# Splitting the deferred tail of each head in two: local attention's value matmul one head late, its normalisation two heads late

## The chip, the cores and the metric

The kernel runs on the 8 cores of one Trainium2 chip. Each core computes its own half of one of four sequences; the cores exchange nothing. The metric is the device time of one execution in microseconds (us), that of the slowest core.

## The reference

The model is one attention layer with a layer norm behind it, then a two-layer block of local attention and a gated feed-forward network, and a last layer norm. What matters here is the local attention of the two-layer block (8 heads of 64, windows of 512):

```python
sim = jnp.einsum('bhwid,bhwjd->bhwij', bq, bk)      # bq scaled by 8
mask = (i < j) | (i > j + WINDOW) | (j == -1)
sim = jnp.where(mask, -jnp.finfo(sim.dtype).max, sim)
attn = jax.nn.softmax(sim, axis=-1)
out = jnp.einsum('bhwij,bhwjd->bhwid', attn, bv)
...
x = x + o @ wo
```

A query attends to the keys of the 512 positions before it and to itself.

## The kernel before

The program is a list of steps for five engines, written by one Python pass. `Sched.step` puts a step at the end of its engine's queue and works out its waits from the resources that it reads and writes: a step waits for the last writer of what it reads, and for the last writer and all readers of what it writes. Each engine runs its steps in the order in which the pass made them. So the order of the calls in the Python text is the order of each queue; nothing reorders it.

The local attention of a layer is `em_innerB1`. It runs over tiles of three blocks of 128 queries (the last tile has two; layer 0 has 23 blocks, so 8 tiles, layer 1 has 17, so 6 tiles), and in a tile over 8 heads. Scores are kept transposed, keys on the partitions. For head h the steps are:

- **qk(h)**, PE, line 1388: seven matmuls of a key block against the tile's queries into PSUM banks 0 to 6 (six matmuls for a tile of two blocks). It writes all seven banks, so it waits for the masks and exponentials of head h-1.
- **m(h)**, DVE, lines 1412 and 1415: adds the triangular masks in PSUM, two instructions for each query block.
- **exp(h)**, ACT, line 1444: seven exponentials from the banks into one of two buffers `B_ex`, by the head's parity.
- **av(h)**, PE, line 1467: fifteen matmuls (ten in a tile of two blocks) of the value blocks, each with a column of ones, against `B_ex`, into bank 7 (`psAVb`). Partitions 0 to 63 get the unnormalised output, partition 64 the sum.
- **f1(h)**, ACT, line 1482: copies bank 7's output to `B_aodd`.
- **f2a(h)** and **f2(h)**, DVE, lines 1488 and 1497: the sum into `rowt`, and its reciprocal.
- **f3(h)**, PE, line 1504: a matmul against ones spreads the reciprocal over the partitions, into bank 7 again. It therefore waits for f2, f1 and f2a.
- **f4(h)**, DVE, line 1514: multiplies `B_aodd` by bank 7.
- **mv(h)**, SP queue, line 338 (the DMA helper): moves `B_aodd` to the head's place in `B_ab`.

The steps av to mv of head h are made by one closure, called after exp(h+1) has been put in its queue. So PE's queue is qk(h), av(h-1), f3(h-1), qk(h+1); ACT's is exp(h), f1(h-1); DVE's is m(h), f2a(h-1), f2(h-1), f4(h-1). After head 7 the last closure is called. Then the tile's output projection (line 1537) uses all eight banks and line 1554 adds them to the residual. A barrier ends the layer's local attention.

Of the kernel before, what the change touches and what calls it, by code (L numbers as in the profile page):

```python
# [242 lines left out]
class Build:  # L243
# [1096 lines left out]
    def em_innerB1(self, l, es_kqv):  # L1340
# [12 lines left out]
        for p in range(4):  # L1353
            for hf in range(2):
# [12 lines left out]

        qts = [(QB + 3 * i, min(3, 16 - (QB + 3 * i)))
               for i in range(-(-qbs // 3))]
        pend1 = [None]  # L1370
        for (qb0, nqb) in qts:
            qtw = nqb * 128
            for h in range(IH):
                p, hh = h // 2, h % 2
                epar = h % 2
                expbi = expbi2[epar]
# [75 lines left out]
                              [(self.bank_res(i), "r") for i in range(7)],  # L1452
                       tag=f"B1e{l}.{h}.{qb0}")

                if pend1[0] is not None:
                    pend1[0]()

                def mkfin(qb0=qb0, nqb=nqb, h=h, p=p, hh=hh, qtw=qtw,
                          l=l, epar=epar, expbi=expbi):
                    def do():  # L1460
                        def emav(eng, d):
                            ii = None
                            for i in range(nqb):
                                for si in range(5):
                                    s_ = i + si
                                    ktc = (qb0 + i - 4 + si) - KB
                                    ii = eng.matmul(
                                        self.psAVb[0:65, i * 128:
                                                   (i + 1) * 128],
                                        V1t[:, ktc * 520 + h * 65:  # L1470
                                            ktc * 520 + h * 65 + 65],
                                        expbi[:, s_ * 384 + i * 128:
                                              s_ * 384 + (i + 1) * 128],
                                        start=(si == 0), stop=(si == 4))
                            return ii
                        S.step("tensor", emav,
                               reads=[("exi", epar), "V1t"],
                               writes=[self.bank_res(7)],
                               tag=f"B1av{l}.{h}.{qb0}")

                        def emf1(eng, d):
                            return eng.copy(out=aodd[0:64, 0:qtw],
                                            in_=self.psAVb[0:64, 0:qtw])
                        S.step("scalar", emf1, reads=[self.bank_res(7)],
                               writes=["aodd"], tag=f"B1f1{l}.{h}.{qb0}")

                        def emf2a(eng, d):
                            return eng.tensor_scalar_max(
                                out=self.rowt[64:65, 0:qtw],
                                in0=self.psAVb[64:65, 0:qtw],  # L1490
                                scalar1=1e-35)
                        S.step("vector", emf2a, reads=[self.bank_res(7)],
                               writes=["rowt", (self.bank_res(7), "r")],
                               tag=f"B1f2a{l}.{h}.{qb0}")

                        def emf2(eng, d):
                            return eng.reciprocal(  # L1497
                                out=self.rowt[64:65, 0:qtw],
                                in_=self.rowt[64:65, 0:qtw])
                        S.step("vector", emf2, reads=["rowt"],  # L1500
                               writes=["rowt"], tag=f"B1f2{l}.{h}.{qb0}")

                        def emf3(eng, d):
                            return eng.matmul(self.psAVb[:, 0:qtw],  # L1504
                                              self.onesPf[64:65, 0:128],
                                              self.rowt[64:65, 0:qtw],
                                              start=True, stop=True)
                        S.step("tensor", emf3,
                               reads=["rowt", "consts", self.bank_res(7)],
                               writes=[self.bank_res(7)],  # L1510
                               tag=f"B1f3{l}.{h}.{qb0}")

                        def emf4(eng, d):
                            return eng.tensor_mul(
                                out=aodd[0:64, 0:qtw],
                                in0=aodd[0:64, 0:qtw],
                                in1=self.psAVb[0:64, 0:qtw])
                        S.step("vector", emf4,
                               reads=[self.bank_res(7), "aodd"],
                               writes=["aodd", (self.bank_res(7), "r")],  # L1520
                               tag=f"B1f4{l}.{h}.{qb0}")
                        rows = (slice(0, 64) if hh == 0 else
                                slice(64, 128))
                        self.dma("sync", ab1[p][rows, 0:qtw],
                                 aodd[0:64, 0:qtw], ["aodd"],
                                 [("ab1", p, hh)], tag=f"B1mv{l}.{h}.{qb0}")
                    return do
                pend1[0] = mkfin()
            if pend1[0] is not None:
                pend1[0]()  # L1530
                pend1[0] = None
            tr0 = qb0 * 128
            for c in range(8):
                def emo(eng, d, c=c, qtw=qtw):
# [426 lines left out]
```

How the kernel before makes its waits and increments, by code:

```python
                def _(eng):  # L221
                    for (waits, emit, n_dma, tag, sk) in steps:
                        for dk, dc in waits.items():
                            eng.wait_ge(sems[dk], dc)
                        if emit is None:
                            continue
                        ctr = [0]
                        def d(instr, sk=sk):
                            ctr[0] += 1
                            return instr.then_inc(sems[sk], 16)
                        last = emit(eng, d)
                        if n_dma:
                            assert ctr[0] == n_dma, (tag, ctr[0], n_dma)
                        else:
                            assert last is not None, (tag,)
                            last.then_inc(sems[ename], 1)
# [1647 lines left out]
        def em(eng, d):  # L1885
            for e in ("gpsimd", "sync", "scalar", "vector"):
                for i in range(NPOOL):
                    if counts.get((e, i)):
                        eng.wait_ge(sems[(e, i)], counts[(e, i)])
            return eng.nop()
```

## Time and profile before

| | us |
|---|---|
| median of the two runs | 10557.92 |
| the runs | 10556.84 and 10559.01 |
| the profiled execution | 10531.72 |
| its span on the slowest core (core 2) | 10530.2 |

Over the span PE is busy 53%, DVE 33%, ACT 20%. The page takes an execution apart: busy time by engine, the span in 40 slices, the chain of work that ended last, the costliest groups of instructions. In a group's row stand the line, the engine, what it writes and reads, its count, its busy time and mean duration, then how long that engine had been idle ahead of these instructions and which engine's work ended the idle time. The local attention lies in two stretches of the span, from about 5719 us on for layer 0 and up to about 9151 us for layer 1.

### The profile page before, as it was taken

The numbers are of one execution on the slowest core, as the hardware profiler recorded it, in microseconds if no ns is written. First come the engines' busy times: TensorE is split into PE (matmuls) and PEld (weight loads), VectorE is DVE, ScalarE is ACT, GpSimd is POOL, SyncE is SP. The second block draws the span as 40 slices with busy tenths as digits, with TensorE's granted clock in tenths as the row PEclk, the third lists the DMA queues.
The fourth block names the chain that finished last, engine by engine and source line by source line (L and its number), as shares of the span: only waits on it lengthen the run. The fifth ranks groups of instructions, "written<-read, shape, count | busy, mean of one in ns | idle before, by whom it ended". The sixth has DMA issues, their size and how long they took to land.

```text
span 10530.2 us, 61827 instructions; the slowest of 8 cores (10490.8 to 10530.2 us)
## 1 busy us (share of the span) xinstructions
PE 5571.8 (53%) x16734; PEld 1865.7 (18%) x16902; DVE 3442.3 (33%) x5564; ACT 2075.5 (20%) x2668; POOL 220.1 (2%) x414
## 2 busy tenths in 40 slices
PE   5544556575776758823344553355564345435552
PEld 2211111111111111101011331122221113212220
DVE  1304333333322322223344554322223345432223
ACT  1002223232433424411011221000001002200000
POOL 1110000000000000000000000000000000000000
PEclk8775555555555555555556555677885565567785
DMA  3321000000000000020000000111100000011112
GB/s 102 94 64 32 23 18 7 23 2 24 4 9 19 1 27 1 1 72 15 20 0 17 5 5 4 34 36 30 26 17 2 17 17 5 6 34 36 30 26 64
DMA packets 210194, 256.00 MB, mean 24 GB/s; under 512 B 49388, under 2 KB 154612, under 8 KB 208840
## 3 DMA queue, kind: packets, MB, share of 16 engines
q1 hardware_dynamic: 179112, 147.67, 5.6%
q0 software_dynamic: 30752, 104.36, 3.4%
q8 instruction: 155, 2.54, 0.1%
q14 instruction: 175, 1.43, 0.0%
HBM read 215.74 MB, written 27.26 MB: 23 GB/s over the span
## 4 chain that ended last, share of the span: by engine, by line
PE 48%; DVE 24%; DMA 12%; issue 7%; ACT 6%; SPq 1%; DVEq 1%; POOL 1%; another core or an unknown queue 0%; ACTq 0%; POOLq 0%
PE psQK L818 8%; PE psAVa L887 4%; DMA F_wst<-w 4%; PE psAVb L887 4%; PE psQK L1745 4%; DVE rowt L930 4%; PE psQK L1760 3%; PE psQK L1797 3%; DVE rb_scr L1242 3%; PE psQK L1205 3%; DVE rowt L1497 3%; DMA A_xqs<-xq 3%; PE psQK L659 2%; PE psAVa L936 2%; ACT A_expb L863 2%
## 5 line engine op out<-in xcount | busy, mean ns | idle before, releaser
L818 PE MATMUL psQK<-A_qh,A_K 64*128 64x512 bf16 x2240 | 1022.2, 621 | 270.6 <-DVE rb_scr L1079 215.1
L863 ACT ACTIVATE A_expb<-psQK,okbandc 128x1536 bf16<-128x1536 f32 (+2 forms) x592 | 834.5, 1413 | 1039.9 <-PE psQK L818 596.4
L1745 PE MATMUL psQK<-F_h,F_w1a 128*128 128x512 bf16 (+3 forms) x1731 | 474.1, 424 | 846.1 <-DVE F_h L1783 408.8
L843 DVE TENSOR_TENSOR psQK<-psQK,mtri1c 128x512 f32<-128x512 f32 x448 | 290.7, 695 | 1230.1 <-PE psQK L818 1230.1
L887 PE MATMUL psAVa<-A_expb,A_V 128*65 128x512 bf16 x1120 | 554.3, 628 | 252.9 <-ACT A_expb L863 184.0
L887 PE MATMUL psAVb<-A_expb,A_V 128*65 128x512 bf16 x1120 | 555.4, 629 | 108.2 <-ACT A_expb L863 107.3
L1205 PE MATMUL psQK<-B_ct,B_wqk 128*128 128x512 bf16 (+2 forms) x751 | 307.9, 585 | 484.8 <-DVE B_ct L378 477.7
L1773 ACT ACTIVATE F_gl<-psQK,F_bg 128x512 bf16<-128x512 f32 (+2 forms) x220 | 146.5, 666 | 1927.6 <-PE psQK L1760 1331.0
L863 ACT ACTIVATE A_expb<-psQK,zcol 128x1536 bf16<-128x1536 f32 (+1 forms) x240 | 333.3, 1398 | 743.5 <-PE psQK L818 409.5
L936 PE MATMUL psAVa<-rowt,onesPf 1*128 1x512 f32 x224 | 228.5, 1121 | 417.6 <-DVE rowt L930 417.6
L1242 DVE RECIPROCAL rb_scr<-rb_scr 2x512 f32<-2x512 f32 (+2 forms) x96 | 295.1, 3074 | 457.8 <-ACT rb_scr L1233 457.8
L1760 PE MATMUL psQK<-F_h,F_w1g 128*128 128x512 bf16 (+3 forms) x1727 | 419.8, 387 | 2.2 <-issue 0.7
L659 PE MATMUL psQK<-A_xbr,A_wb 128*128 128x512 bf16 x941 | 268.2, 452 | 267.4 <-DVE A_xbr L635 205.9
L1504 PE MATMUL psAVb<-rowt,onesPf 1*128 1x384 f32 (+1 forms) x224 | 173.8, 877 | 406.3 <-DVE rowt L1497 406.3
L1783 DVE SCALAR_TENSOR_TENSOR F_h<-psQK,F_ba,F_gl 128x512 bf16<-128x512 f32 (+2 forms) x220 | 159.1, 723 | 694.3 <-ACT F_gl L1773 686.2
L818 PEld LDWEIGHTS psQK<-A_qh,A_K 64*128 64x128 bf16 x2240 | 189.8, 119 | 1083.7 <-issue 1083.7
L1745 PEld LDWEIGHTS psQK<-F_h,F_w1a 128*128 128x128 bf16 (+1 forms) x1760 | 185.9, 108 | 1093.9 <-issue 942.4
L930 DVE RECIPROCAL rowt<-rowt 1x512 f32<-1x512 f32 x112 | 374.5, 3344 | 11.5
L1797 PE MATMUL psQK<-F_h,F_w 128*128 128x512 bf16 (+2 forms) x1291 | 303.6, 385 | 89.6 <-DVE F_h L1783 87.5
L1217 ACT CAST vb_scr<-psQK 128x512 bf16<-128x512 f32 (+2 forms) x96 | 52.9, 551 | 1456.5 <-PE psQK L1205 1432.6
L843 DVE TENSOR_TENSOR psQK<-psQK,mtri2c 128x512 f32<-128x512 f32 x256 | 165.3, 694 | 475.8 <-PE psQK L818 475.8
L1497 DVE RECIPROCAL rowt<-rowt 1x384 f32<-1x384 f32 (+1 forms) x112 | 272.1, 2430 | 11.5
(215 smaller groups left out, 5990.3 us busy)
## 6 DMA issues: line engine op xcount, KB each, us to landing
F_wst<-w SPq DMA_DIRECT2D x672, 64.0 KB, 2.0
A_xs<-xk POOLq DMA_DIRECT2D x128, 256.0 KB, 5.0
A_xqs<-xq POOLq DMA_DIRECT2D x98, 256.0 KB, 3.0
F_wst<-w SPq DMA_DIRECT2D x42, 512.0 KB, 3.6
A_xs<-xq POOLq DMA_DIRECT2D x56, 256.0 KB, 5.3
xpos<-rb_scr POOLq DMA_DIRECT2D x32, 256.0 KB, 3.0
x_own<-xpos SPq DMA_DIRECT2D x16, 512.0 KB, 6.0
B_wst<-wqkv SPq DMA_DIRECT2D x32, 256.0 KB, 2.7
```

The lines of the kernel that those rows point to most:

```text
L659: ii = eng.matmul(self.bank(c % 4), wb[dc][:, c * 128:(c + 1) * 128], xbr[dc][:, 0:512], start=(dc == 0), stop=(dc == 7))
L818: ii = eng.matmul(self.psQK[:, (base + i) * 512: (base + i + 1) * 512], Kt[hp][64 * side:64 * side + 64, kt * 128:(kt + 1) * 128], qh[hp][ ...
L843: return eng.tensor_tensor(out=self.psQK[:, (base + i) * 512: (base + i + 1) * 512], in0=self.psQK[:, (base + i) * 512: (base + i + 1) * 512],
L863: ii = eng.activation(out=expb[par][:, a * 512:bnd * 512], in_=self.psQK[:, (base + a) * 512: (base + bnd) * 512], func=AF.Exp, scale=0.12 ...
L887: ii = eng.matmul(ps[0:65, :], Vt[:, kt * 1040 + (2 * hp + side) * 65: kt * 1040 + (2 * hp + side) * 65 + 65], expb[par][:, i * 512: (i + ...
L930: return eng.reciprocal(out=self.rowt[64:65, :], in_=self.rowt[64:65, :])
L1205: ii = eng.matmul(self.bank(bk)[:, 0:tw], wqk[dc][:, p * 128:(p + 1) * 128], ct[dc][:, 0:tw], start=(dc == 0), stop=(dc == 7))
L1242: return eng.reciprocal(out=self.rb[0:2, 0:tw], in_=self.rb[0:2, 0:tw])
L1497: return eng.reciprocal(out=self.rowt[64:65, 0:qtw], in_=self.rowt[64:65, 0:qtw])
L1745: ii = eng.matmul(self.bank(bka)[0:cw, 0:tw], w1a[dc][:, ci * 128:ci * 128 + cw], hbuf[dc][:, hofs:hofs + tw], start=(dc == 0), stop=(dc = ...
L1760: ii = eng.matmul(self.bank(bkg)[0:cw, 0:tw], w1g[dc][:, ci * 128:ci * 128 + cw], hbuf[dc][:, hofs:hofs + tw], start=(dc == 0), stop=(dc = ...
L1797: ii = eng.matmul(self.bank(c)[:, 0:tw], w2q[ci][0:cw, c * 128:(c + 1) * 128], h2q[ci][0:cw, 0:tw], start=(ci == 0), stop=(ci == len(quart ...
```

## The change

The closure is split in two. `mkav` makes av alone, `mkfin` the rest (f1 to mv). Two lists hold what has been put off. In each head's turn, after exp(k) is in its queue, the ending of head k-2 is put in the queues first, if two are waiting, and then av(k-1). After head 7 the loop at the end of the tile puts out the ending of head 6, then av(7), then the ending of head 7. Everything else, the instructions' shapes and the buffers included, is as it was.

```diff
--- before.py
+++ after.py
@@ -1367,7 +1367,7 @@
 
         qts = [(QB + 3 * i, min(3, 16 - (QB + 3 * i)))
                for i in range(-(-qbs // 3))]
-        pend1 = [None]
+        avq, finq = [], []
         for (qb0, nqb) in qts:
             qtw = nqb * 128
             for h in range(IH):
@@ -1452,11 +1452,13 @@
                               [(self.bank_res(i), "r") for i in range(7)],
                        tag=f"B1e{l}.{h}.{qb0}")
 
-                if pend1[0] is not None:
-                    pend1[0]()
-
-                def mkfin(qb0=qb0, nqb=nqb, h=h, p=p, hh=hh, qtw=qtw,
-                          l=l, epar=epar, expbi=expbi):
+                if len(finq) == 2:
+                    finq.pop(0)()
+                if avq:
+                    avq.pop(0)()
+
+                def mkav(qb0=qb0, nqb=nqb, h=h, l=l, epar=epar,
+                         expbi=expbi):
                     def do():
                         def emav(eng, d):
                             ii = None
@@ -1477,7 +1479,10 @@
                                reads=[("exi", epar), "V1t"],
                                writes=[self.bank_res(7)],
                                tag=f"B1av{l}.{h}.{qb0}")
-
+                    return do
+
+                def mkfin(qb0=qb0, nqb=nqb, h=h, p=p, hh=hh, qtw=qtw, l=l):
+                    def do():
                         def emf1(eng, d):
                             return eng.copy(out=aodd[0:64, 0:qtw],
                                             in_=self.psAVb[0:64, 0:qtw])
@@ -1525,10 +1530,15 @@
                                  aodd[0:64, 0:qtw], ["aodd"],
                                  [("ab1", p, hh)], tag=f"B1mv{l}.{h}.{qb0}")
                     return do
-                pend1[0] = mkfin()
-            if pend1[0] is not None:
-                pend1[0]()
-                pend1[0] = None
+                avq.append(mkav())
+                finq.append(mkfin())
+            while finq or avq:
+                if len(finq) == 2:
+                    finq.pop(0)()
+                elif avq:
+                    avq.pop(0)()
+                else:
+                    finq.pop(0)()
             tr0 = qb0 * 128
             for c in range(8):
                 def emo(eng, d, c=c, qtw=qtw):
```

## Rows read from the trace of the kernel before

**Rows 1.** Page, costliest groups: what, count | busy, mean ns | idle before, releaser
```profile
L1504 PE MATMUL psAVb<-rowt,onesPf 1*128 1x384 f32 (+1 forms) x224 | 173.8, 877 | 406.3 <-DVE rowt L1497 406.3
```

**Rows 2.** Instructions of line 1504: duration ns min/median/max, first and last start, forms
```profile
L1504 PE MATMUL psAVb<-rowt,onesPf x224: 626/842/976, 5746.8 to 9141.9; 1*128 1x384 f32 x96, 1*128 1x256 f32 x16
```

**Rows 3.** Timeline, one wide round: start us, duration us, engine, line, operation, count, [idle]
```profile
6031.84 1.67 PE L1388 MATMUL psQK<-B_Q,B_K 64*128 64x128 bf16 x6
...
6033.54 1.57 PEld L1467 LDWEIGHTS psAVb<-B_ex,B_V 128*65 128x65 bf16 x15 [0.30 <-issue]
6033.54 1.81 PE L1467 MATMUL psAVb<-B_ex,B_V 128*65 128x128 bf16 x15
...
6034.72 0.29 DVE L1415 TENSOR_TENSOR psAVa<-psAVa,mULb 128x128 f32<-128x128 f32 x1
...
6035.53 0.56 DVE L1488 TENSOR_SCALAR rowt<-psAVb 1x384 f32<-1x384 f32 x1 [0.52 <-PE psAVb L1467]
...
6036.19 2.54 DVE L1497 RECIPROCAL rowt<-rowt 1x384 f32<-1x384 f32 x1
6037.58 0.40 ACT L1444 ACTIVATE B_ex<-psAVa,bias_own 128x128 bf16<-128x128 f32 x1
6037.83 0.48 ACT L1482 CAST B_aodd<-psAVb 64x384 bf16<-64x384 f32 x1
...
6039.09 1.61 PE L1504 MATMUL psAVb<-rowt,onesPf 1*128 1x384 f32 x2 [3.74 <-DVE rowt L1497]
...
6040.64 1.67 PE L1388 MATMUL psQK<-B_Q,B_K 64*128 64x128 bf16 x6
6040.88 0.55 DVE L1514 TENSOR_TENSOR B_aodd<-B_aodd,psAVb 64x384 bf16<-64x384 bf16 x1 [2.15 <-PE psAVb L1504]
```

**Rows 4.** Timeline, the end of a wide tile (qk(7), f4(6), av(7))
```profile
6049.44 1.67 PE L1388 MATMUL psQK<-B_Q,B_K 64*128 64x128 bf16 x6
...
6058.48 0.55 DVE L1514 TENSOR_TENSOR B_aodd<-B_aodd,psAVb 64x384 bf16<-64x384 bf16 x1 [2.15 <-PE psAVb L1504]
...
6059.28 1.78 PE L1467 MATMUL psAVb<-B_ex,B_V 128*65 128x128 bf16 x15 [0.97 <-DVE B_aodd L1514]
```

**Rows 5.** Timeline, the start of the next tile (qk(0), last of exp(0), qk(1))
```profile
6076.56 0.92 PE L1388 MATMUL psQK<-B_Q,B_K 64*128 64x128 bf16 x6 [0.26 <-DVE x_own L1554]
...
6081.45 0.40 ACT L1444 ACTIVATE B_ex<-psAVa,bias_own 128x128 bf16<-128x128 f32 x1
...
6082.10 1.65 PE L1388 MATMUL psQK<-B_Q,B_K 64*128 64x128 bf16 x6 [4.57 <-ACT B_ex L1444]
```

**Rows 6.** Timeline of single engines, narrow tile: one round, then the tile's end
```profile
9097.67 1.24 PE L1388 MATMUL psQK<-B_Q,B_K 64*128 64x128 bf16 x6
...
9100.12 2.09 ACT L1444 ACTIVATE B_ex<-psQK,bias_own 128x128 bf16<-128x128 f32 x6 [4.07 <-PE psAVb L1467]
9102.07 0.37 ACT L1482 CAST B_aodd<-psAVb 64x256 bf16<-64x256 f32 x1
...
9129.86 1.24 PE L1388 MATMUL psQK<-B_Q,B_K 64*128 64x128 bf16 x6
9131.03 1.27 PE L1467 MATMUL psAVb<-B_ex,B_V 128*65 128x128 bf16 x10
9135.11 1.19 PE L1504 MATMUL psAVb<-rowt,onesPf 1*128 1x256 f32 x2 [2.81 <-DVE rowt L1497]
...
9136.48 0.41 DVE L1514 TENSOR_TENSOR B_aodd<-B_aodd,psAVb 64x256 bf16<-64x256 bf16 x1 [1.72 <-PE psAVb L1504]
...
9137.14 1.25 PE L1467 MATMUL psAVb<-B_ex,B_V 128*65 128x128 bf16 x10 [0.84 <-DVE B_aodd L1514]
```

**Rows 7.** Transfers into B_ab (line 338): us from issue to landing
```profile
DMA to landing us min/median/max: 1.7/1.8/3.6
```

**Rows 8.** Stretches (projection, rounds): us, busy of five engines, PE clock, DMA, GB/s
```profile
6069.56:6076.50 6.94, 6.73 (x32) 3.48 (x32) 3.92 (x8) 0.00 (x0) 0.00 (x0) 0.80 0.00 0
6084.00:6137.00 53.00, 30.52 (x148) 17.44 (x147) 29.76 (x55) 18.59 (x48) 0.00 (x0) 0.50 0.02 5
```

## The prediction

> **What bounds the kernel now.** I read the page first, then the instructions of the lines that the diff moves, with their forms and counts, then the timeline of a few rounds, and last the granted clock of single stretches. In the inner attention stage (the loop that the diff touches) no engine is full: the heads follow one another in a chain, and the page's group for the broadcast matmul of line 1504 shows PE idle 406.3 us ahead of it, all of that for the reciprocal of line 1497 [rows 1]. Its instructions come in two sizes, 1x384 and 1x256, 96 and 16 matmul pairs, so 112 heads: 12 tiles of three query blocks and 2 tiles of two, eight heads each [rows 2].
>
> I call the steps of head h qk(h) (line 1388), m(h) (the masks, 1412 and 1415), exp(h) (1444), av(h) (1467), and of its ending f1 (copy on ACT, 1482), f2a (1488), f2 (reciprocal, 1497), f3 (1504), f4 (1514) and mv (the store, line 338). One round of a wide tile runs from qk at 6031.84 to the next qk at 6040.64, so 8.80 us [rows 3]. The reader should see three things in it. PE goes qk, av, then nothing until f3 at 6039.09. What ends that idle time is DVE: f2a at 6035.53, right behind av, and f2 for 2.54 us. Beside it ACT runs exp(h) and only then f1, from 6037.83 to 6038.31, so f1 is over before f2 is (6038.73). The round is qk, av, f2a, f2, f3 in one chain; masks, exponentials, f1, f4 and the store lie beside it.
>
> **The change part by part.** Nothing is added or removed: the same 112 times the same instructions, in another order on each queue. Where PE had qk(k), av(k-1), f3(k-1), it gets qk(k), f3(k-2), av(k-1). ACT gets exp(k), f1(k-2), and DVE gets m(k), f2a(k-2), f2(k-2), f4(k-2). av(k-2) now ends before qk(k) starts, so f2a(k-2) and f1(k-2) have their data a round early. But their place in their queues is still behind m(k) and exp(k), and these still wait for qk(k). So f3(k-2) can't start soon after qk(k).
>
> *When f3 starts.* By ACT: f1 ends at 6038.31, 6.47 us after its round's qk [rows 3]; that path (qk, masks, exp, f1) has nothing of av in it and stays as it is. f3 writes the bank that f1 reads, so it waits for f1. From ACT's end to PE's start the nearest row has 0.25 us (exp ends at 6081.85, qk starts at 6082.10 [rows 5]), and from the reciprocal's end to f3 it is 0.36 us [rows 3]. I take 0.30, which gives qk + 6.77; the ends are 6.72 and 6.87 (0.40). By DVE: the last mask ends at 6035.01, f2a starts there, f2 0.66 later, takes 2.54, and f3 follows after 0.36: qk + 6.73. Both ways say the same, so f3 moves only from qk + 7.25 to qk + 6.77.
>
> What the rows say of a queue's order carries this: in the round shown, f1 has its data when av ends at 6035.35 and still starts at 6037.83, directly behind the last exponential [rows 3]. The Trainium skill says so as a rule too (TensorE: Matmul & The Clock Gate, section "Architectural detail: the array is 16× 32×32, not 1× 128×128"): the Scalar and Vector engines are strict FIFO, and only TensorE lets some weight loads go ahead. By the rule and the row the sum is the one below; without them, if f1 and f2a could run as soon as av is done, it would be that of the first rival.
>
> *What follows f3.* av(k-1) writes bank 7, which f4(k-2) reads, and now stands directly behind f3(k-2). So f4 comes onto the path: f3 to f4 takes 1.79 us (6039.09 to 6040.88 [rows 3]) and f4 to av 0.80 (6058.48 to 6059.28, the tile's end, the one place where av now stands directly behind f3 and f4 [rows 4]). Before, qk of the next head lay between them and hid f4 entirely; that cover is gone. Then av itself, which lay beside f1 and the exponentials, precedes qk(k+1) on PE: 1.70 us, as qk to av takes for as many columns (6031.84 to 6033.54), with 1.57 (its weight loads) and 1.81 (av's whole duration) as ends [rows 3]. qk(k+1) waits for nothing else: exp(k) is over before f1(k-2).
>
> A steady round is then 6.77 + 1.79 + 0.80 + 1.70 = 11.06 us instead of 8.80: +2.26. PE's stall for the reciprocal does not vanish; it becomes a stall for f1 and f2 of an older head, and a second one for f4 stands behind it.
>
> *A wide tile.* Head 0 is as before. Round 1 (qk(1) to qk(2)) has no ending in it any more: it is as long as qk, masks and exp, 6.14 + 0.25 = 6.39 instead of 8.80, so -2.41. Rounds 2 to 6 are steady: 5 x 2.26 = +11.30. From qk(7) to av(7) it took 9.84 (6049.44 to 6059.28 [rows 4]); now it is 6.77 + 1.79 + 0.80 to av(6), 5.55 from av(6) to f3(6) (as 6033.54 to 6039.09) and 2.59 to av(7), together 17.50: +7.66. From av(7) to the output projection and the next tile nothing changes. Sum +16.55, times 12: +198.6.
>
> *A narrow tile.* The mean round is (9129.86 - 9097.67) / 5 = 6.44 [rows 6]. f1 ends 4.77 after qk, f3 at 5.07; f3 to f4 1.37, f4 to av 0.66, av to qk 1.17: 8.27, so +1.83 in 5 rounds. Round 1 is 4.54 + 0.25 = 4.79, so -1.65. From qk(7) to av(7) 7.28 becomes 5.07 + 2.03 + 4.08 + 2.03 = 13.21: +5.93. Sum +13.43, times 2: +26.9.
>
> *Edits at nothing.* The store mv now leaves the SP queue about two rounds later for each head, and f1(k-2) waits for mv(k-3), which shares the buffer. It lands 1.7 to 3.6 us after its issue [rows 7]; f4(k-3) ends about 1.95 us before qk(k) (0.25 ahead of av, 1.70 ahead of qk), so the store is down at most 2 us after qk(k), and f1 wants it at 5.99. It would cost only from about 4 us more. The exponentials' two buffers: av(k-2), the last reader, stands ahead of qk(k) on PE, so exp(k) waits for nothing new. The rowt row is free likewise.
>
> The sum is +225 us. With the low ends (6.72 and 1.57, the narrow tiles in proportion) a wide tile gives 5 x 2.08 + 7.61 - 2.41 = +15.6 and the whole some 212; with the high ones (6.87 and 1.81) 5 x 2.47 + 7.76 - 2.41 = +17.7, in all some 242. Against the profiled execution's own 10531.7 us this gives 10757. That execution is 26 us under the median of the runs, 10557.9; on the median it gives 10783.
>
> **The rivals.** *The endings get off the path.* If f3(k-2) found f1 and f2 done when qk(k) is over, rounds would be as long as qk, masks and exp: 6.39 in six rounds (-2.41 each) and +2.59 at the drain (1.70 + 2.59 + 8.14 - 9.84), so -11.9 for a wide tile, some -7.9 for a narrow one, in all about -158: 10400 us, not slower. It decides where f3 starts: 4.51 us after qk is the break-even (8.80 - 1.79 - 0.80 - 1.70). For it speaks that the data are a round old; against it the place of f1 behind exp [rows 3]. Chance 0.05.
>
> *The clock rises.* The rounds run at a granted clock of 0.50, the lower level of 1.2 GHz [rows 8]. Where PE has the upper level, qk takes 0.92 instead of 1.67 [rows 3, 5]. With the same share off f3 and av (0.72 and 0.75) a steady round would be 11.06 - 2.22 = 8.84 and round 1 5.64, and from qk(7) to the end of the tile 4.4 us would go: -3.16 + 0.20 + 7.66 - 4.41, some +0.3 a tile, no change: 10562. But PE does the same matmuls in a longer round with longer gaps, so I see no reason for a rise. Chance 0.05.
>
> *The clock falls where it is high.* The projection that ends a tile runs at 0.80 [rows 8], and the qk behind it in 0.92 us [rows 5]. At 0.50 the projection would take 6.94 x 0.80 / 0.50 = 11.1 us, 4.2 more, and qk 0.75 more: 4.9 in 14 tiles, +69, in all 10852. Against it: the work just ahead of the projection, av(6), f3(6), av(7), f3(7), stands as before. The Trainium skill has the lower level as TensorE's default, which activity releases (same page, section "What's actually happening"); by it the rounds, which get less dense, stay low, and this rival has only the projection and the qk behind it to lose. Chance 0.05.
>
> **How the numbers follow.** The forecast has 0.85, the rivals 0.05 each. 2% is 211 us here, about what a measurement of this kernel can tell from no change. The forecast's +225 (2.1%) lies only just above: with its own range, 212 to 242, and some 26 us between executions, I put 0.63 of its 0.85 above 2% and 0.22 within. Slower is 0.63 + 0.05 = 0.68; within 2% is 0.22 + 0.05 + 0.04 = 0.31; 0.01 of the first rival is for faster by over 2%. The likeliest case's own range is 10744 to 10826 (10770 to 10800 and 26 us either way); taking in the falling clock above and a margin of some 10 us below, it is 10735 to 10855, which leaves out the first two rivals.
>
> **What would show it.** Right: in the timeline of a wide tile a steady round of 11 us; PE in the order qk, f3, av with an idle stretch of some 5 us ahead of f3 that f1 (ACT, line 1482) or the reciprocal ends, and one of about 1 us ahead of av that f4 ends; f1 still directly behind the last exponential; a first round of 6.4 us. The total of PE's waits for f4 grows from the 14 tile ends to nearly every head. Wrong: rounds at 6.4 or 8.8 us, f1 starting ahead of exp, PE's clock above 0.5 within rounds, or ACT waiting for the store.

## The result and the profile after

The changed kernel is slower: a median of 10791.71 us (11 runs) against 10554.51 us (10 runs), a ratio of 1.0235 with a 95% interval of 1.0211 to 1.0260. Two of the ten runs of before, 10678.93 and 10682.66 us, were slow ones, over 1.5% above the fastest, and the ratio leaves them out. The forecast was 10783.

The page of the changed kernel (its slowest core, core 5), the same group as [rows 1]: what, count | busy, mean ns | idle before, releaser. The lines have moved: f1 is 1487, f2 1502, f3 1509, f4 1519, av 1469, the output projection 1547.

```profile
L1509 PE MATMUL psAVb<-rowt,onesPf 1*128 1x384 f32 (+1 forms) x224 | 173.8, 877 | 506.3 <-ACT B_aodd L1487 394.5
```

PE's idle time ahead of f3 has grown from 406.3 us to 506.3, and most of it no longer ends with the reciprocal but with ACT's copy f1. The table of waits of the same core (engine, what it writes and line, what it waited for: us in total, times, longest) has the rest, and of before, on core 2, the last row has its counterpart:

```profile
PE psAVb L1509 <- ACT B_aodd L1487: 394.5, 82, 5.2
...
PE psAVb L1509 <- DVE rowt L1502: 111.8, 30, 5.3
...
PE psAVb L1469 <- DVE B_aodd L1519: 94.1, 98, 1.3
```

```profile
PE psAVb L1467 <- DVE B_aodd L1514: 13.8, 14, 1.1
```

av now waits for f4 98 times, seven heads in each of 14 tiles, 94.1 us in all; before it did so 14 times, at the tile ends, 13.8 us in all. One steady round of a wide tile, in order of time on core 2 (start us, duration us, engine, line, operation, count, [idle]), to be laid beside [rows 3]:

```profile
6040.01 1.67 PE L1388 MATMUL psQK<-B_Q,B_K 64*128 64x128 bf16 x6
...
6042.90 0.29 DVE L1415 TENSOR_TENSOR psAVa<-psAVa,mULb 128x128 f32<-128x128 f32 x1
6043.22 0.56 DVE L1493 TENSOR_SCALAR rowt<-psAVb 1x384 f32<-1x384 f32 x1
6043.39 0.73 ACT L1444 ACTIVATE B_ex<-psQK,bias_halo 128x128 bf16<-128x128 f32 x2 [7.97 <-DVE psAVa L1415]
6043.88 2.54 DVE L1502 RECIPROCAL rowt<-rowt 1x384 f32<-1x384 f32 x1
...
6045.76 0.40 ACT L1444 ACTIVATE B_ex<-psAVa,bias_own 128x128 bf16<-128x128 f32 x1
6046.01 0.48 ACT L1487 CAST B_aodd<-psAVb 64x384 bf16<-64x384 f32 x1
...
6046.78 1.61 PE L1509 MATMUL psAVb<-rowt,onesPf 1*128 1x384 f32 x2 [4.99 <-ACT B_aodd L1487]
6048.57 0.55 DVE L1519 TENSOR_TENSOR B_aodd<-B_aodd,psAVb 64x384 bf16<-64x384 bf16 x1 [2.15 <-PE psAVb L1509]
...
6049.37 1.78 PE L1469 MATMUL psAVb<-B_ex,B_V 128*65 128x128 bf16 x15 [0.98 <-DVE B_aodd L1519]
...
6051.09 1.67 PE L1388 MATMUL psQK<-B_Q,B_K 64*128 64x128 bf16 x6
```

A round is 11.08 us, not 8.80. The row to dwell on is ACT's at 6043.39: ACT had been idle for 7.97 us, and f1's data, which the av of the round before had finished at 6040.08 (start 6038.30 and 1.78 us), lay ready for 5.9 us. f1 still ran only at 6046.01, behind the exponentials, because it stands behind them in ACT's queue. f2a on DVE ran at 6043.22, behind the masks, for the same reason. f3 then starts 6.77 us after qk, and f4 and av follow it one by one; PE does nothing else until av.

Where the whole time went can be read from the lines of qk and of the residual addition: the first start of the one and the last start of the other bound each layer's local attention. On core 2 the two stages took 676.3 and 505.6 us before, 808.5 and 603.9 after: 1181.9 against 1412.4, so +230.5; core by core it is 225 to 231. The medians lie 237 us apart; the few us of difference are within the spread of the other stages (last section).

### The profile page after: what moved, and what is told of

Its sections match the earlier page's. It is cut to its first block, busy times and chain, and to the rows that moved or that the text cites. A ratio compares the mean times of both kernels' runs of the same rounds, so it can differ in the third digit from the quotient of the medians.

```text
span 10804.5 us, 61883 instructions; the slowest of 8 cores (10725.8 to 10804.5 us)
## 1 busy us (share of the span) xinstructions
PE 5672.1 (52%) x16902; PEld 1884.3 (17%) x16902; DVE 3442.7 (32%) x5564; ACT 2077.0 (19%) x2668; POOL 219.3 (2%) x414
## 4 chain that ended last, share of the span: by engine, by line
PE 48%; DVE 22%; DMA 12%; ACT 8%; issue 7%; SPq 1%; DVEq 1%; POOL 1%; ACTq 0%; POOLq 0%
PE psQK L818 8%; PE psAVa L887 4%; PE psQK L1755 4%; DMA F_wst<-w 4%; PE psAVb L887 4%; PE psQK L1770 4%; DVE rowt L930 3%; PE psQK L1807 3%; PE psQK L1205 3%; DVE rb_scr L1242 3%; ACT B_ex L1444 3%; DMA A_xqs<-xq 3%; PE psQK L659 2%; PE psAVa L936 2%; ACT A_expb L863 2%
## 5 line engine op out<-in xcount | busy, mean ns | idle before, releaser
L1755 PE MATMUL psQK<-F_h,F_w1a 128*128 128x512 bf16 (+2 forms) x1760 | 497.8, 437 | 833.4 <-DVE F_h L1793 406.8
L1770 PE MATMUL psQK<-F_h,F_w1g 128*128 128x512 bf16 (+2 forms) x1760 | 452.5, 407 | 0.0
L1509 PE MATMUL psAVb<-rowt,onesPf 1*128 1x384 f32 (+1 forms) x224 | 173.8, 877 | 506.3 <-ACT B_aodd L1487 394.5
L1807 PE MATMUL psQK<-F_h,F_w 128*128 128x512 bf16 (+2 forms) x1320 | 329.4, 406 | 86.1 <-DVE F_h L1793 86.1
L1444 ACT ACTIVATE B_ex<-psQK,bias_own 128x384 bf16<-128x384 f32 (+2 forms) x464 | 191.9, 509 | 492.1 <-DVE psAVa L1415 388.8
```

Source lines behind the costliest of these rows:

```text
L1444: ii = eng.activation(out=expbi[:, s_ * 384 + lo:s_ * 384 + hi], in_=src, func=AF.Exp, scale=8.0, bias=col[:])
L1755: ii = eng.matmul(self.bank(bka)[0:cw, 0:tw], w1a[dc][:, ci * 128:ci * 128 + cw], hbuf[dc][:, hofs:hofs + tw], start=(dc == 0), stop=(dc = ...
L1770: ii = eng.matmul(self.bank(bkg)[0:cw, 0:tw], w1g[dc][:, ci * 128:ci * 128 + cw], hbuf[dc][:, hofs:hofs + tw], start=(dc == 0), stop=(dc = ...
L1807: ii = eng.matmul(self.bank(c)[:, 0:tw], w2q[ci][0:cw, c * 128:(c + 1) * 128], h2q[ci][0:cw, 0:tw], start=(ci == 0), stop=(ci == len(quart ...
```

## Experiments: which wait holds f3

The theory of the prediction is **two locks**, a lock being a wait that is by itself enough to hold a step back: f3(k-2) is held by f1 behind exp(k) on ACT and, nearly as long, also by f2 behind m(k) on DVE; and on top of that f4 is no longer hidden. The rivals are each of the two alone, PE's own order, and f4 still hidden. The stage figures below are the two stages' sum as above, on one core of each run; of before it is 1182, of the changed kernel 1412.

### f1 alone moved ahead of the exponentials

```diff
+                if len(finq) == 2:
+                    for part in ('f1',):
+                        finq[0][part]()
+
                 def emm(eng, d, nqb=nqb):
...
                 if len(finq) == 2:
-                    finq.pop(0)()
+                    fin = finq.pop(0)
+                    for part in ('f2', 'f34'):
+                        fin[part]()
                 if avq:
```

(The ending is split into the functions f1, f2 and f34; m and exp follow where the first lines stand.)

> The changed kernel, with one step moved: f1(k-2), the copy on ACT, stands ahead of exp(k) instead of behind it. The theory of two locks says that f3(k-2) is held twice, by f1 behind exp(k) (qk + 6.77 us) and by f2 behind m(k) (qk + 6.73). Taking away one lock then gives next to nothing: steady rounds of 11.0 us, the whole still some +230 us over the kernel before (10785), and PE's idle time ahead of f3 put down to the reciprocal in place of ACT's copy. The rival is that ACT's copy alone is the cause, as the trace of the changed kernel has it (394 of 506 us of PE's wait for f3 end with it): f3 then waits only for what it waited for before, rounds fall to about 9 us and the whole to within 60 us of the kernel before.

Measured: 10811.5 us, ratio to before 1.0249 (1.0213 to 1.0284), the stage 1412.7 us: no change from the changed kernel. The timeline of a round:

```profile
6041.53 1.67 PE L1388 MATMUL psQK<-B_Q,B_K 64*128 64x128 bf16 x6
6041.80 0.47 ACT L1493 CAST B_aodd<-psAVb 64x384 bf16<-64x384 f32 x1 [5.17 <-PE psAVb L1475]
...
6045.40 2.54 DVE L1509 RECIPROCAL rowt<-rowt 1x384 f32<-1x384 f32 x1
...
6048.30 1.61 PE L1517 MATMUL psAVb<-rowt,onesPf 1*128 1x384 f32 x2 [4.99 <-DVE rowt L1509]
```

f1 now starts at qk + 0.27 instead of + 6.00, and it gains nothing: f3 starts at qk + 6.77 as before, and the same 4.99 us of PE's idle time now carry the reciprocal's name. So the releaser that the rows of the changed kernel name was not the one that set f3's start: there f1 ended last (6046.49, f2 at 6046.42), but the handover, the time from the one step's end to f3's start, is longer behind the reciprocal, as the next run shows.

### The reciprocal left out, in the changed kernel and in the kernel before

```diff
-                        def emf2(eng, d):
-                            return eng.reciprocal(
-                                out=self.rowt[64:65, 0:qtw],
-                                in_=self.rowt[64:65, 0:qtw])
-                        S.step("vector", emf2, reads=["rowt"],
-                               writes=["rowt"], tag=f"B1f2{l}.{h}.{qb0}")
```

> The changed kernel without f2, the reciprocal (the outputs are then scaled by the sum instead of divided by it). The theory of two locks: f1 behind exp(k) still holds f3 at qk + 6.77, so steady rounds stay at 11.1 us; only the two endings at each tile's end, where nothing else is in the way, lose some 2.6 us each, 5 us a tile and 65 to 70 us in all: about 10722. The rival, that PE is still waiting for reciprocals as it was before the change: 2.5 us off every one of 112 endings, rounds of 8.6 us, the whole at about 10520.

Measured: 10705.79 us, ratio 1.0168 (1.0123 to 1.0213), the stage 1342.9 us on core 3, 70 less than the changed kernel. Rounds are 10.99 us (qk at 6036.20 and 6047.19):

```profile
6036.20 1.67 PE L1388 MATMUL psQK<-B_Q,B_K 64*128 64x128 bf16 x6
...
6042.19 0.48 ACT L1487 CAST B_aodd<-psAVb 64x384 bf16<-64x384 f32 x1
...
6042.82 1.61 PE L1502 MATMUL psAVb<-rowt,onesPf 1*128 1x384 f32 x2 [4.84 <-ACT B_aodd L1487]
```

Taking 2.5 us of work out of every round takes 0.09 us off it. f3 now starts 0.15 us behind f1's end (6042.67), at qk + 6.62; in the changed kernel it started 0.36 behind f2's end, at qk + 6.77. So the locks lie 0.15 us apart, f2's being the later. The 70 us come from the two endings at each tile's end, as expected: from qk(7) to f4(7) a wide tile takes 19.54 us instead of 24.77.

> The kernel before without f2, the reciprocal (the outputs are then scaled by the sum instead of divided by it): what the stall that its chain of waits puts down to the reciprocal is worth. The theory: f1(k-1) behind exp(k) stands right behind the reciprocal, at qk + 6.62 us for f3, so a round goes only from 8.80 to 8.17 (0.63 less, though PE's waits for the reciprocal are 3.7 us a round); the two endings at the tile's end lose 2.6 each. 7 us a wide tile, 93 in all: 10462. The rival, that the reciprocal's wait is all there is: 2.5 us or more off each of 112 heads, 10275 or less.

Measured: 10459.59 us, ratio 0.9909 (0.9878 to 0.9940), the stage 1095 us, 87 less than before. A round is 8.16 us:

```profile
6001.87 1.67 PE L1388 MATMUL psQK<-B_Q,B_K 64*128 64x128 bf16 x6
...
6007.86 0.48 ACT L1482 CAST B_aodd<-psAVb 64x384 bf16<-64x384 f32 x1
...
6008.48 1.61 PE L1497 MATMUL psAVb<-rowt,onesPf 1*128 1x384 f32 x2 [3.10 <-ACT B_aodd L1482]
```

```profile
PE psAVb L1497 <- ACT B_aodd L1482: 302.7, 102, 3.5
```

Most of the 406.3 us that [rows 1] puts down to the reciprocal were not on offer: without any reciprocal PE still waits 302.7 us for f1, which in a round stands behind the exponentials and lets f3 start only 0.63 us sooner (qk + 6.61, before 7.25). The second lock was there before the change.

### The reciprocal alone, and both, moved ahead

The same edit as the first with ('f2',) ahead and ('f1', 'f34') behind, and with ('f1', 'f2') ahead and ('f34',) behind.

> The changed kernel with only f2a(k-2) and f2(k-2) moved ahead of m(k) on DVE; f1(k-2) stays behind exp(k) on ACT. The theory of two locks: f2 pushes m(k) back to qk + 3.5 us, exp(k) then ends at about 7.8 and f1(k-2), still behind it, at 8.1, so f3 starts at qk + 8.4 and the steady round grows from 11.08 to 12.7: half of the repair is worse than none. 1.6 us in five rounds and once at the tile's end, some 130 us in all over the changed kernel: about 10920. The rival, that the reciprocal is the lock and the run with f1 moved alone did nothing for that reason: f3 at qk + 3.9, rounds near 8.2, the whole at 10545.

Measured: 10916.5 us, ratio 1.0349 (1.0316 to 1.0382), the stage 1507.8 us, 95 over the changed kernel; rounds of 12.51 us:

```profile
6003.93 1.67 PE L1388 MATMUL psQK<-B_Q,B_K 64*128 64x128 bf16 x6
...
6004.84 2.54 DVE L1509 RECIPROCAL rowt<-rowt 1x384 f32<-1x384 f32 x1
...
6008.90 2.15 ACT L1448 ACTIVATE B_ex<-psQK,bias_halo 128x128 bf16<-128x128 f32 x5 [9.41 <-DVE psAVa L1419]
...
6011.52 0.48 ACT L1493 CAST B_aodd<-psAVb 64x384 bf16<-64x384 f32 x1
...
6012.15 1.61 PE L1517 MATMUL psAVb<-rowt,onesPf 1*128 1x384 f32 x2 [6.44 <-ACT B_aodd L1493]
```

The reciprocal is done 4.8 us before f3, and f3 is later than ever, at qk + 8.22: the reciprocal keeps the masks waiting, these the exponentials, these f1. The stage grew by 95 us and not by 130, since only four rounds of a tile grow: round 2 takes 10.90 us.

> The changed kernel with both steps moved: f1(k-2) ahead of exp(k) on ACT, f2a(k-2) and f2(k-2) ahead of m(k) on DVE; PE's order is that of the changed kernel. The theory of two locks: f2 starts 0.94 us after qk and f3 at about qk + 3.85; m(k) is pushed back to qk + 3.5 by f2, exp(k) ends at 7.9, f4 comes behind m(k) at 5.6, av at 6.4, and the round is 8.15 us instead of 11.08; with the tile's end the whole is some 245 us under the changed kernel, about 10 under the kernel before: 10543 (10510 to 10580). The rival, that PE's order (av between f4 and the next qk) costs the time whatever the other queues do: rounds of 10 us or more, the whole above 10680.

Measured: 10543.45 us, ratio 0.9981 (0.9946 to 1.0016); the stage 1146 us, 266 less than the changed kernel and 36 less than before. Rounds of 8.11 us, PE alone on core 6:

```profile
6062.57 1.67 PE L1388 MATMUL psQK<-B_Q,B_K 64*128 64x128 bf16 x6
...
6066.38 1.61 PE L1517 MATMUL psAVb<-rowt,onesPf 1*128 1x384 f32 x2 [2.03 <-DVE rowt L1509]
6068.97 1.78 PE L1475 MATMUL psAVb<-B_ex,B_V 128*65 128x128 bf16 x15 [0.97 <-DVE B_aodd L1527]
6070.68 1.67 PE L1388 MATMUL psQK<-B_Q,B_K 64*128 64x128 bf16 x6
```

Alone, the one edit gives 0 and the other costs 95 us; together they give 266. That is what two locks on one step look like. PE's order here is that of the changed kernel, so that order alone does not cost the time: f3 starts at qk + 3.81, the 0.97 us for f4 ahead of av are still there, and the round is nevertheless shorter than before the change.

## Experiments: the cover of f4

In both kernels, the scores of the first key block go to free columns of bank 6, and f3 and f4 use bank 0 (the masks and exponentials follow the scores, which the cut leaves out). Then f3 no longer writes what f1 reads, so the edit also takes f1 off f3's waits:

```diff
-                               if s_ < 6 else self.psAVa[:, lo:hi])
+                               if 0 < s_ < 6 else self.psAVa[:, lo:hi])
...
-                            return eng.matmul(self.psAVb[:, 0:qtw],
+                            return eng.matmul(self.psQK[:, 0:qtw],
                                               self.onesPf[64:65, 0:128],
...
-                               reads=["rowt", "consts", self.bank_res(7)],
-                               writes=[self.bank_res(7)],
+                               reads=["rowt", "consts"],
+                               writes=[self.bank_res(0)],
```

> The changed kernel with a PSUM bank of its own for f3: the first key block's scores go to free columns of bank 6, f3 writes bank 0 and f4 reads it there, so av(k-1) no longer waits for f4(k-2). Orders of all queues as in the changed kernel. The theory: f3 stays at qk + 6.77, av follows it after 1.6 us instead of 2.6; steady rounds of 10.1 us, 1.0 less in five rounds and twice at the end of a tile, 7 us a tile and 95 in all: 10697. The rival, that f4 was hidden (only the late f3 costs): no change, 10790.

Measured: 10706.25 us, ratio 1.0157 (1.0110 to 1.0203), the stage 1310 us, 102 less than the changed kernel. Rounds of 9.95 us (the first matmul of qk, now in bank 6, stands in a row of its own):

```profile
6038.01 0.28 PE L1388 MATMUL psAVa<-B_Q,B_K 64*128 64x128 bf16 x1
...
6044.68 1.61 PE L1510 MATMUL psQK<-rowt,onesPf 1*128 1x384 f32 x2 [4.89 <-DVE rowt L1503]
6046.22 1.81 PE L1470 MATMUL psAVb<-B_ex,B_V 128*65 128x128 bf16 x15
6046.46 0.55 DVE L1520 TENSOR_TENSOR B_aodd<-B_aodd,psQK 64x384 bf16<-64x384 bf16 x1 [2.04 <-PE psQK L1510]
6047.96 0.28 PE L1388 MATMUL psAVa<-B_Q,B_K 64*128 64x128 bf16 x1
```

av starts 1.54 us after f3 instead of 2.59, while f4 runs beside it. f3 itself starts at qk + 6.67, 0.10 sooner, and only behind the reciprocal: with f1 off its waits the other lock still holds it. The next run gives the kernel before the same bank; the two together price the cover.

> The kernel before with f3 in bank 0, as in the run that gave the changed kernel the same: av no longer waits for f4. The theory: in the order of the kernel before, qk stands between f3 and the next av and hides f4, so rounds stay at 8.80 us and only av(7) at the end of a tile comes 1.0 earlier: 14 us in all, 10541, no difference that can be measured. The rival, that the handover of bank 7 costs in every round whatever the order: 1.0 in each round, 95 us in all, 10460.

Measured: 10526.52 us, ratio 0.9974 (0.9950 to 0.9999), the stage 1165.6 us, 16 less than before. Rounds are 8.70 us (f3 at 6029.87, 6038.57 and 6047.27):

```profile
6038.57 1.61 PE L1505 MATMUL psQK<-rowt,onesPf 1*128 1x384 f32 x2 [3.64 <-DVE rowt L1498]
...
6040.36 0.55 DVE L1515 TENSOR_TENSOR B_aodd<-B_aodd,psQK 64x384 bf16<-64x384 bf16 x1 [2.05 <-PE psQK L1505]
...
6041.82 1.81 PE L1468 MATMUL psAVb<-B_ex,B_V 128*65 128x128 bf16 x15
```

f4 runs at 6040.36 while PE does qk; av at 6041.82 would not have waited for it anyway. The rounds are 0.10 us shorter than forecast because f3 starts 0.26 us behind the reciprocal's end, where it was 0.36; why is open. The same edit is worth 102 us in one order and 16 in the other: with f4 out of the way in both, the change costs 1310 - 1166 = 144 us instead of 230, so some 86 of the 230 are f4's lost cover. The split is good to some 10 us, since the 14 projections, which no edit touches, take 92.8 us before (core 2) and 103.3 here (core 3). The rest is av, which no longer lies beside the reciprocal but behind f3: in bank 0 f3 comes 0.48 us sooner in the round than before the change (6.67 against 7.15), and av then adds 1.73 to the way to the next qk (3.28 against 1.55).

## A version without the locks

av(k-1), f1, f2a and f2 one head late; f3, f4 and the store two heads late; f3 in bank 0; two copies each of the row and of the output buffer, so that the steps of two heads don't wait for each other. The cut shows the order of the calls alone. The run changes all of this at once; what each part is worth it does not tell.

```diff
-                if len(finq) == 2:
-                    finq.pop(0)()
                 if avq:
                     avq.pop(0)()
+                    finq[-1][0]()
+                if len(finq) == 2:
+                    finq.pop(0)[1]()
```

> A version after the theory: av(k-1) with f1, f2a and f2 one head late, f3, f4 and the store two heads late, f3 in bank 0, two buffers each for the copy and for the reciprocal's row (the second row is the free scratch tile of the projection stage). PE has qk(k), av(k-1), f3(k-2), ACT exp(k), f1(k-1), DVE m(k), f2a(k-1), f2(k-1), f4(k-2). Theory: f3(k-2) finds its reciprocal done about 3 us before it is due, av waits for f1 and f2a alone, and the round is what qk, masks and exp need: 6.39 us instead of 8.80, in a narrow tile 4.79. 17.9 us less a wide tile, 12.4 a narrow one, 240 in all: 10315 (10280 to 10360). The rival, that DVE (m, f2a, f2, f4: 5.2 us of work in the round) or bank 7 holds it: a round of 8.1 as the chain av, f2a, f2, f3, f4, av would give, 10490.

Measured: 10343.91 us, ratio to before 0.9803 (0.9773 to 0.9833), the stage 961 us, 221 less than before and 451 less than the changed kernel. Two starts of qk are 5995.48 and 6001.86, a round of 6.38:

```profile
5998.90 1.64 PE L1514 MATMUL psQK<-rowt,onesPf 1*128 1x384 f32 x2
...
5999.74 2.54 DVE L1506 RECIPROCAL rb_scr<-rb_scr 1x384 f32<-1x384 f32 x1
...
6001.45 0.48 ACT L1491 CAST B_aodd<-psAVb 64x384 bf16<-64x384 f32 x1
...
6001.86 0.26 PE L1389 MATMUL psAVa<-B_Q,B_K 64*128 64x128 bf16 x1 [1.31 <-ACT B_ex L1446]
...
6002.32 0.55 DVE L1524 TENSOR_TENSOR B_aodd<-B_aodd,psQK 64x384 bf16<-64x384 bf16 x1
```

f3 starts with no wait, the reciprocal beside it belongs to the next head, and what PE waits for is the exponentials, which qk must wait for in any order of this program. The round is as forecast. The stage is 19 us over the forecast: a wide tile takes 68.1 to 70.7 us from one projection to the next where 67.5 was expected. About 1 us of that is at the tile's end, which has a lock of its own:

```profile
6034.21 1.78 PE L1472 MATMUL psAVb<-B_ex,B_V 128*65 128x128 bf16 x15 [1.78 <-DVE rowt L1506]
...
6036.76 2.54 DVE L1506 RECIPROCAL rb_scr<-rb_scr 1x384 f32<-1x384 f32 x1
...
6039.33 0.55 DVE L1524 TENSOR_TENSOR B_aodd<-B_aodd,psQK 64x384 bf16<-64x384 bf16 x1
...
6040.13 1.61 PE L1514 MATMUL psQK<-rb_scr,onesPf 1*128 1x384 f32 x2 [2.57 <-DVE B_aodd L1524]
```

f4(6) stands behind f2(7) in DVE's queue, and f3(7), which shares bank 0 with it, waits: it starts 0.83 us behind the reciprocal in all 12 wide tiles, where 0.26 is the handover in bank 0. The other half microsecond is av(7), 6.81 us after qk(7), which waits for f1(6) behind exp(7). The trace names the reciprocal of head 6, which av does not read; at the 14 tile ends av(7) starts 0.36 to 0.45 us behind f1(6), and anything from 0.00 to 0.38 behind that reciprocal. The rest, some 5 us, I did not follow up.

## Why the prediction was right

- **f3 at qk + 6.77.** Measured 6.77 (6040.01 to 6046.78), but which lock sets it was named the wrong way round. The sum took ACT's handover to f3 as 0.30 us, chosen between the 0.25 from exp to qk and the 0.36 behind the reciprocal; without the reciprocal it measures 0.15 (6.62 for f1's way). DVE's way, summed as 6.73, is the 6.77 that was found: f2a starts at 6043.22, 0.03 behind the last mask's end. So the mechanism was right, and the agreement to the hundredth was luck. It mattered little, because the two ways lie 0.15 us apart; that each alone is enough to hold f3 is shown by the moves of f1 alone and f2 alone.
- **f4's cover.** f3 to f4 1.79, f4 to av 0.80, as taken from [rows 3, 4]. With bank 0 f3 to av shrinks from 2.59 to 1.54 us, so the cover is worth 1.05 a round; the rest of the 1.13 by which the round shrinks (11.08 to 9.95) is the earlier f3.
- **av on PE's path.** av to qk 1.72 (6049.37 to 6051.09), taken as 1.70.
- **The round.** 11.08 against 11.06, and round 1 of a tile 6.37 against 6.39.
- **The tile.** From qk(7) to av(7) 17.47 us against 17.50. From projection to projection a wide tile takes 102.0 to 103.2 us against 85.1 to 86.1 before: about +17.1, forecast +16.55. A narrow tile takes 78.2 and 78.4 against 65.1 and 65.0: +13.2, forecast +13.4.
- **The half microsecond that is over.** It is a small share of the third rival, the clock that falls where it is high. The projection's group of matmuls, the whole kernel on core 2 (before first, changed second), grew from 75.5 to 83.6 us busy:

```profile
L1537 PE MATMUL psQK<-B_ab,B_wo 128*128 128x384 bf16 (+1 forms) x336 | 75.5, 398 | 38.6 <-DMA B_ab<-B_aodd 38.6
```

```profile
L1547 PE MATMUL psQK<-B_ab,B_wo 128*128 128x384 bf16 (+1 forms) x336 | 83.6, 429 | 38.6 <-DMA B_ab<-B_aodd 38.6
```

The round and the projection of the tile in the timeline above, in the columns of [rows 8]:

```profile
6040.01:6051.09 11.08, 5.11 (x26) 2.90 (x25) 4.93 (x9) 3.09 (x8) 0.00 (x0) 0.50 0.02 4
6100.63:6108.30 7.67, 7.46 (x32) 3.69 (x32) 3.90 (x8) 0.00 (x0) 0.00 (x0) 0.72 0.00 0
```

The projection ran at a granted clock of 0.72 for 7.67 us, where [rows 8] has 0.80 and 6.94. The rival had put 69 us on a projection, and the qk behind it, at the lower level throughout; what came is some 8 us on core 2. On core 0, where the 14 projections take 97.3 us before and 98.1 after, the stages grow by 225 us, as summed. Within the round the clock is 0.50 as before, so the second rival's rise did not happen.

- **The sum.** +230.5 us in the two stages against +225. The interval of the ratio, 1.0211 to 1.0260, is +223 to +274 us on 10554.5 and holds both. It lies clear of 2% by little: up to 211 us would have been within, and the text had left 0.31 for that.
- **Stores.** The transfers into B_ab land after 1.7 to 3.8 us (core 5), and f1's waits for them come to 20.5 us on core 2 in the whole kernel, against 21.8 before: no new cost, as forecast.

## What to carry to other kernels

A step that is put off until its data are surely there gains nothing while it stands behind newer work in its engine's queue: before delaying, ask on each engine what stands ahead of the step and what that waits for. Where a row of waits names one releaser, work out the next latest arrival as well: taking away one of two near-equal waits gained nothing here (f1 alone), and it may cost (f2 alone, 95 us). Before delaying by whole heads, look where the steps of two heads meet in one buffer, as f4 and av did in bank 7.

## What the runs showed of the hardware

The handover from an engine's end to f3's start on PE is not one number: 0.15 us behind ACT's copy, 0.36 behind DVE's reciprocal. It is not a matter of the engine alone: behind the reciprocal it is 0.26 where f3 writes bank 0 and does not wait for ACT, and av(7) of the version without locks starts 0.36 to 0.45 behind the same copy. What sets it stays open. The trace names the releaser by its recorded end, and so it named the wrong one here.

The parts of the program that no edit here touches are not equally long. Between the two layers' local attentions lie 2242 to 2273 us on the eight cores of before, but 2318 and 2332 us on cores 4 and 5 of the changed kernel, at mean granted clocks of 0.596 and 0.594, against 2247 us on its core 2 at 0.600. In that stretch itself the granted clock is 0.66 and 0.65 on cores 4 and 5, 0.69 on core 2. It is why the stage figures above, which agree between the cores of a run to a few microseconds, carry the readings, and the whole times only bound them. What sets the clock of these cores stays open.
